# Graph attention on eight cores: low half of y's values on GpSimd, y's row sums on VectorE, x ahead of y in the ramp

## The chip, the cores and the metric

The kernel runs on all eight cores of one Trainium2 chip. The metric is the device time of the slowest core in microseconds. Before the change it is 75.15 us, the median of three runs (74.81 to 75.88 us).

## The reference

`x` is 4096 x 128, `y` is 4096 x 128, `adj` is a 4096 x 4096 matrix of zeros and ones. In short:

```python
h      = relu(layernorm(x))
cos    = l2norm(h) @ l2norm(y).T                # 4096 x 4096
P      = softmax(cos + (1 - adj) * -1e10)       # over y's rows
result = x + 0.5 * (P @ y) + 0.5 * h
```

A cosine is at most 1, so the kernel takes the exponential without subtracting a maximum, multiplies by `adj`, and divides by the row's sum at the end.

## The kernel before, in words

Each core has 512 rows of x (four tiles of 128) and all of y (32 tiles of 128 rows). Scores are held transposed: a tile t is 128 rows of y by the core's 512 rows of x. Every product is taken in 16-bit halves: a factor is split into a high half and a low half, and three of the four products are summed in PSUM.

**Ramp.** x is loaded, its mean is taken off, negatives are cut, its rows are scaled to length one (`unit_x`), turned by TensorE and split into `xt_hi` and `xt_lo`. y goes the same way, in batches of four tiles: squares (`y_squares`), a floor under their row sums (`y_floor`, line 396), the power -1/2 on GpSimd (`y_scales`, 220), the scaled rows (`to_unit`, 227), transposes on TensorE (`turn`), the high half on ScalarE (`y_hi`) and the low half on VectorE (`y_lo`). The values, y itself times `y_scale`, are split likewise: `v_hi` on ScalarE, `v_lo` on VectorE (407). `y_scale` comes from a bound on the largest row of y. For tiles 0 to 15 the bound takes the row sums; tiles 16 to 23 and 24 to 31 are each squared whole in one instruction (lines 357 and 469), and the sum of all their squares stands for them. The maximum goes through VectorE, one TensorE matmul (630), VectorE (482) and GpSimd (258).

**Loop.** For tile t: TensorE forms the scores (three matmuls of 512 columns; lines 554, 557, 560), ScalarE takes the exponential in place (314), VectorE multiplies by `adj` (418), ScalarE writes `w_hi` (325), VectorE writes `w_lo` (425), and TensorE adds the weighted values into two banks (four rows of tiles, three matmuls each; 585, 587, 588). For the 14 even tiles from 4 to 30 there is no VectorE mask: GpSimd computes `absent` (244) and a fourth matmul (564) adds a large negative score to each absent pair.

**Order.** Every engine has its own queue, written out by hand, and semaphores between them. TensorE's step t is: scores of tile t + 5, `turn` in every fourth step up to 20, values of tile t. The scores have five banks, so those of tile t + 5 wait for `w_lo` of tile t. VectorE's step t is: mask of t, `w_lo` of t - 2, then what is listed for that step: late squares, floors, `y_lo`, `v_lo`. Tiles 16 to 31 are squared a second time in the loop, one tile at a time, for their row sums: eight on ScalarE, eight on VectorE, in the steps of `LATE_STEPS`. GpSimd's loop has no wait on the step as such: it runs until a semaphore holds it. It adds y up, four tiles at a time (`fold`, line 239), for the small term that TensorE adds near the end (601), in which every pair has a tiny weight.

SyncE issues all loads at the start: x in two, y in five pieces (tiles 0-3, 4-7, 8-15, 16-23, 24-31), then adjacency in sixteen pieces of two tiles.

## Time and profile before

| | before |
|---|---|
| median of three runs | 75.15 us |
| the profiled execution | 75.2 us |
| its span on the slowest core (core 5) | 73.4 us |
| spans of the eight cores | 71.6 to 73.4 us |
| TensorE busy | 59.8 us, 82% |
| VectorE busy | 61.1 us, 83% |
| ScalarE busy | 53.5 us, 73% |
| GpSimd busy | 46.9 us, 64% |

The span runs from the first to the last instruction of a core; what the execution has beyond it lies around the program. Busy time is a union of intervals, so overlapping instructions count once. A matmul's duration in the rows is longer than its distance to the next one, because matmuls are pipelined: the distances between starts give the rate. The same holds in a small way for VectorE, where the next instruction starts about 0.08 us ahead of the end shown.

### The profile page before, as it was taken

To read this page: it belongs to the slowest core of one execution; us is meant where nothing else is said; L and a number is where in the kernel's file an instruction comes from. 1 tells how busy PE (TensorE), PEld (TensorE's weight loads), DVE (VectorE), ACT (ScalarE), POOL (GpSimd) and SP (SyncE) were. 2 spreads that over 40 slices of the span, in tenths; PEclk is the share of its full clock that TensorE was granted. 3 is DMA by queue.
4 is the path that set the end of the run, shared out by engine and by line. 5 is a ranking of instruction groups with operands and counts; after the bars stand their busy time and mean duration, and the time that the engine had idled before them with its cause. 6 is when DMAs were issued, how large, how long until landed. Compare 5 with 4: busy or idle time off the path is not lost.

```text
span 73.4 us, 1607 instructions; the slowest of 8 cores (71.6 to 73.4 us)
## 1 busy us (share of the span) xinstructions
PE 59.8 (82%) x549; PEld 40.6 (55%) x549; DVE 61.1 (83%) x138; ACT 53.5 (73%) x135; POOL 46.9 (64%) x61
## 2 busy tenths in 40 slices
PE   0399009999868899999899979998999999999910
PEld 0132007372455657767566847784668678689900
DVE  0391286984999999999999999999999999999460
ACT  6156194967859995999797599969986988994000
POOL 5705825895733993499959928995999999800000
PEclk9999975558999999999999999999999999999999
DMA  0979999999999989999300000000000000000012
GB/s 10 198 163 201 283 310 406 388 388 342 362 275 335 324 272 391 379 359 333 132 33 0 0 0 0 0 0 9 4 0 0 0 0 0 9 0 0 0 58 89
DMA packets 3608, 11.11 MB, mean 151 GB/s; under 512 B 400, under 2 KB 912, under 8 KB 3600
## 3 DMA queue, kind: packets, MB, share of 16 engines
q1 hardware_dynamic: 3600, 11.01, 46.4%
q8 instruction: 4, 0.07, 0.4%
q14 instruction: 4, 0.03, 0.2%
HBM read 10.75 MB, written 0.26 MB: 150 GB/s over the span
## 4 chain that ended last, share of the span: by engine, by line
PE 37%; DVE 26%; ACT 13%; DMA 10%; issue 7%; SPq 2%; DVEq 0%
DMA y_sb<-y 10%; DVE w_lo L425 10%; DVE squares_y L387 7%; PE scores L554 6%; DVE scores L418 6%; ACT w_hi L325 6%; PE sums L585 5%; PE scores L557 5%; PE sums L587 5%; PE scores L560 5%; PE sums L588 5%; ACT scores L314 3%; PE scores L564 2%; PE turned L596 2%; PE scores L615 1%
## 5 line engine op out<-in xcount | busy, mean ns | idle before, releaser
L587 PE MATMUL sums<-v,w_hi 128*128 128x128 f16 x128 | 23.5, 222 | 0.0
L585 PE MATMUL sums<-v,w_hi 128*128 128x129 f16 x128 | 23.5, 220 | 0.0
L588 PE MATMUL sums<-v,w_lo 128*128 128x129 f16 x128 | 23.4, 219 | 0.0
L425 DVE SCALAR_TENSOR_TENSOR w_lo<-scores,w_hi 128x512 f16<-128x512 f32 x32 | 21.4, 678 | 0.3 <-ACT w_hi L325 0.2
L314 ACT ACTIVATE scores<-scores 128x512 f32<-128x512 f32 x32 | 19.0, 594 | 2.4 <-PE scores L560 1.3
L325 ACT ACTIVATE w_hi<-scores 128x512 f16<-128x512 f32 x32 | 18.9, 598 | 1.1 <-DVE scores L418 1.1
L554 PE MATMUL scores<-xt_hi,yt_hi 128*128 128x512 f16 x32 | 13.0, 405 | 3.3 <-DVE w_lo L425 2.7
L224 POOL TENSOR_TENSOR unit_scale_y<-floored_y,neg_half 128x4 f32<-128x4 f32 (+1 forms) x9 | 9.3, 1041 | 8.8 <-DVE floored_y L399 8.8
L587 PEld LDWEIGHTS sums<-v,w_hi 128*128 128x128 f16 x128 | 12.5, 97 | 2.6
L585 PEld LDWEIGHTS sums<-v,w_hi 128*128 128x128 f16 x128 | 12.4, 97 | 2.6
L557 PE MATMUL scores<-xt_lo,yt_hi 128*128 128x512 f16 x32 | 12.7, 398 | 0.0
L244 POOL TENSOR_SCALAR absent<-adj 128x512 bf16<-128x512 f32 x14 | 10.9, 781 | 2.9 <-DMA adj<-adj_t 2.9
L588 PEld LDWEIGHTS sums<-v,w_lo 128*128 128x128 f16 x128 | 12.7, 99 | 0.0
L560 PE MATMUL scores<-xt_hi,yt_lo 128*128 128x512 f16 x32 | 12.6, 395 | 0.0
L418 DVE TENSOR_TENSOR scores<-scores,adj 128x512 f32<-128x512 f32 x18 | 12.3, 687 | 0.1
L239 POOL TENSOR_TENSOR y_fold<-y_fold,y_sb 128x512 f32<-128x512 f32 x8 | 10.1, 1263 | 0.1
L387 DVE CUSTOM_DVE_ANT_0 squares_y<-y_sb 128x128 f32<-128x128 f32 x14 | 8.6, 630 | 1.7 <-DMA y_sb<-y 1.7
L409 DVE SCALAR_TENSOR_TENSOR v<-y_sb,y_scale,v 128x512 f16<-128x512 f32 (+2 forms) x9 | 8.9, 996 | 0.0
L233 POOL TENSOR_TENSOR unit_y<-y_sb,unit_scale_y 128x512 f32<-128x512 f32 (+1 forms) x8 | 7.9, 988 | 0.6
L299 ACT ACTIVATE squares_y<-y_sb 128x128 f32<-128x128 f32 x18 | 5.6, 310 | 3.0 <-DMA y_sb<-y 2.8
L305 ACT CAST yt_hi<-turned 128x512 f16<-128x512 f32 x7 | 4.1, 586 | 3.6 <-PE turned L596 3.6
L607 PE MATMUL scores<-warm 128*128 128x512 f16 x10 | 4.1, 592 | 3.1 <-DMA x_sb<-x 3.1
(79 smaller groups left out, 77.8 us busy)
## 6 DMA issues: line engine op xcount, KB each, us to landing
adj<-adj_t SPq DMA_DIRECT2D x16, 512.0 KB, 17.0
y_sb<-y SPq DMA_DIRECT2D x3, 512.0 KB, 9.0
y_sb<-y SPq DMA_DIRECT2D x2, 256.0 KB, 5.5
x_sb<-x SPq DMA_DIRECT2D x2, 128.0 KB, 2.2
out<-result SPq DMA_DIRECT2D x2, 128.0 KB, 1.8
```

The lines of the kernel that those rows point to most:

```text
L244: pool.tensor_scalar(absent[:, i, :], adj[:, t, :], -1.0, 1.0, ALU.add, ALU.mult).then_inc(absent_done, 1)
L314: act.activation(weights_of(t), scores[t % SLOTS][:], ACT.Exp, scale=1.0 / SCALE ** 2).then_inc(exp_ready, 1)
L325: act.activation(w_hi[:, t % W_SLOTS, :], weights_of(t), ACT.Copy, scale=PSCALE).then_inc(hi_ready, 1)
L387: dve.tensor_tensor_reduce(squares_y[:, t, :], y_sb[:, t, :], y_sb[:, t, :], SCALE ** -2, 0.0, ALU.mult, ALU.add, row_sumsq(t, t + 1)).the ...
L418: dve.tensor_tensor(weights_of(t), weights_of(t), adj[:, t, :], ALU.mult).then_inc(masked, 1)
L425: dve.scalar_tensor_tensor(w_lo[:, t % W_SLOTS, :], weights_of(t), PSCALE, w_hi[:, t % W_SLOTS, :], ALU.mult, ALU.subtract).then_inc(lo_re ...
L554: pe.matmul(s[:], yt_hi[:, tile], xt_hi[:], start=True, stop=False)
L557: pe.matmul(s[:], yt_hi[:, tile], xt_lo[:], start=False, stop=False)
L560: last = pe.matmul(s[:], yt_lo[:, tile], xt_hi[:], start=False, stop=t not in WALL_STEPS)
L585: pe.matmul(bank[:, o:o + ACC_W], hi, high, start=(t == 0 and j % PER_BANK == 0), stop=False, skip_group_check=True)
L587: pe.matmul(bank[:, o:o + D], hi, low, start=False, stop=False, skip_group_check=True)
L588: return pe.matmul(bank[:, o:o + ACC_W], lo, high, start=False, stop=(t == MT - 1), skip_group_check=True)
```

## The change

It has three parts.

1. Low half of the values. For batches 1 to 7, `v_lo` on VectorE goes. GpSimd writes y times `y_scale` into a new tile `scaled_y` and subtracts the high half from it, in two instructions with a semaphore between. ScalarE's `v_hi` of a batch moves two steps earlier, to step 4b - 1. Batch 0 stays as it was.
2. Sum of y's rows. GpSimd's eight folds and the clearing of `y_fold` go. VectorE sums eight tiles at a time with a reduce that reads y at a stride of one tile's row (512 bytes), in steps 7, 14, 17 and 20. GpSimd still adds the four parts.
3. Ramp and norms. In the ramp VectorE and ScalarE finish x's rows before the squares of y's tiles 4 to 15. The squares of tiles 16 to 31, which the bound needs anyway, are kept, and their row sums are taken from them with two reduces of 1024 columns in steps 5 and 11. The sixteen second squarings go. Powers are taken for eight tiles at once for tiles 8 to 31.

```diff
-ACT_TILES = (0, 1, 2, 3, 4, 5, 8, 9, 10, 11) + tuple(range(EARLY_TILES, MT, 2))
-DVE_TILES = tuple(t for t in range(MT) if t not in ACT_TILES)
+ACT_TILES = (0, 1, 2, 3, 4, 5, 8, 9, 10, 11)
+DVE_TILES = tuple(t for t in range(EARLY_TILES) if t not in ACT_TILES)
-FLOOR_GROUPS = ((0, 4), (4, 8), (8, 16), (16, 20), (20, 24), (24, 28), (28, 32))
-SCALE_GROUPS = ((0, 2), (2, 4), (4, 8), (8, 12), (12, 16), (16, 20), (20, 24), (24, 28), (28, 32))
+FLOOR_GROUPS = ((0, 4), (4, 8), (8, 16)) + LATE_GROUPS
+SCALE_GROUPS = ((0, 2), (2, 4), (4, 8), (8, 16)) + LATE_GROUPS
-LATE_STEPS = (6, 7, 10, 11, 14, 15, 18, 19)
-FLOOR_STEPS = (8, 12, 16, 20)
+LATE_STEPS = (5, 11)
+FLOOR_STEPS = (6, 12)
-SCALE_STEPS = (4, 9, 13, 17, 21)
-FOLD_STEPS = (10, 12, 15, 18, 20, 23, 25, 27)
+SCALE_STEPS = (8, 14)
+FOLDS = 4
+FOLD_STEPS = (7, 14, 17, 20)
...
 GpSimd
-            def fold(b):
-                pool.wait_ge(folded, b + 1)
-                pool.tensor_tensor(y_fold[:], y_fold[:], batch(y_sb, b), ALU.add).then_inc(folded, 1)
+            def v_low(b):
+                pool.wait_ge(v_hi_done, b + 2)
+                if b > 1:
+                    pool.wait_ge(v_low_done, b - 1)
+                pool.tensor_scalar(scaled_y[:], batch(y_sb, b), y_scale[:, 0:1], 0.0, ALU.mult,
+                                   ALU.add).then_inc(scaled_done, 1)
+                pool.wait_ge(scaled_done, b)
+                pool.tensor_tensor(batch(v, b)[:, :, D + 1:VW], scaled_y[:], batch(v, b)[:, :, 0:D],
+                                   ALU.subtract).then_inc(v_low_done, 1)
...
+                if t % BATCH == 3 and t + 1 < MT:
+                    v_low((t + 1) // BATCH)
                 if t in SCALE_STEPS:
                     y_scales(SCALE_STEPS.index(t) + 4)
-                if t in FOLD_STEPS:
-                    fold(FOLD_STEPS.index(t))
...
 ScalarE, ramp
-            y_squares(0, 6)
-            deviations(1)
-            y_squares(6, 9)
+            y_squares(0, 4)
             act.wait_ge(x_scale_done, 1)
             (unit_x of tile 3)
-            y_squares(9, 10)
+            deviations(1)
...
-                y_squares(10 + i, 11 + i)
+                y_squares(4 + 4 * i, 8 + 4 * i)
 ScalarE, loop
-                if t in LATE_STEPS:
-                    y_squares(*late_tiles(t))
-                if t % BATCH == 1:
-                    v_hi(t - 1, t - 1 + BATCH)
+                if t % BATCH == 3 and t + 1 < MT:
+                    v_hi(t + 1, t + 1 + BATCH)
...
 VectorE
+            def late_sumsq(group):
+                t0, t1 = LATE_GROUPS[group]
+                dve.tensor_reduce(sumsq_y[:, t0:t1], squares_y[:, t0:t1, :], AX.X, ALU.add).then_inc(y_late_sumsq, 1)
+            def fold(i):
+                tiles = slice(i * MT // FOLDS, (i + 1) * MT // FOLDS)
+                dve.tensor_reduce(y_fold[:, i, :], y_sb[:, tiles, :].rearrange("p t d -> p d t"), AX.X,
+                                  ALU.add).then_inc(folded, 1)
 ramp
             y_floor(0)
-            y_squares(0, 14)
             (unit_x of tiles 0 to 2, unit_y of tiles 0 and 1)
-            y_floor(1)
-            y_squares(14, 16)
+            y_squares(0, 8)
             (xt_lo, then yt_lo of each half of batch 0; between the halves:)
+                if i == 0:
+                    y_squares(8, 14)
+            y_floor(1)
+            y_squares(14, 16)
             y_floor(2)
 loop
                 if t in LATE_STEPS:
-                    y_squares(*late_tiles(t))
+                    late_sumsq(LATE_STEPS.index(t))
                 if t in FLOOR_STEPS:
+                    dve.wait_ge(y_late_sumsq, FLOOR_STEPS.index(t) + 1)
                     y_floor(FLOOR_STEPS.index(t) + 3)
-                if t % BATCH == 1:
-                    v_lo(t - 1, t - 1 + BATCH, t // BATCH + 2)
+                if t in FOLD_STEPS:
+                    fold(FOLD_STEPS.index(t))
 TensorE
-                elif t == 1 or t % BATCH == 0:
-                    pe.wait_ge(v_ready, t // BATCH + 2)
+                elif t == 1:
+                    pe.wait_ge(v_ready, 2)
+                elif t % BATCH == 0:
+                    pe.wait_ge(v_low_done, t // BATCH)
```

## Rows read from the trace of the kernel before

**Rows 1.** Stretches of core 5: length, busy us (instructions) per engine, TensorE clock, DMA share, GB/s.
```profile
10.00:15.00 5.00, 3.92 (x13) 2.31 (x14) 4.37 (x19) 3.97 (x15) 2.90 (x3) 0.52 1.02 392
30.00:40.00 10.00, 9.61 (x99) 6.70 (x98) 10.00 (x19) 9.53 (x25) 8.50 (x9) 1.00 0.57 202
55.00:65.00 10.00, 10.00 (x108) 7.30 (x107) 9.99 (x16) 8.62 (x17) 8.54 (x9) 1.00 0.01 2
```
**Rows 2.** Waits: who waited for whom, total us, times, longest us.
```profile
POOL unit_scale_y L224 <- DVE floored_y L399: 8.8, 7, 2.3
PEld scores L554 <- DVE w_lo L425: 4.2, 8, 1.2
```
**Rows 3.** Two of VectorE's groups, 23 to 53.1 us: busy us, mean ns | idle before.
```profile
L387 DVE CUSTOM_DVE_ANT_0 squares_y<-y_sb 128x128 f32<-128x128 f32 x8 | 6.7, 834 | 0.0
L409 DVE SCALAR_TENSOR_TENSOR v<-y_sb,y_scale,v 128x512 f16<-128x512 f32 x5 | 5.7, 1144 | 0.0
```
**Rows 4.** VectorE in order of time, in the loop: start, us, what.
```profile
25.51 1.55 DVE L409 SCALAR_TENSOR_TENSOR v<-y_sb,y_scale,v 128x512 f16<-128x512 f32 x1
...
29.38 0.28 DVE L387 CUSTOM_DVE_ANT_0 squares_y<-y_sb 128x128 f32<-128x128 f32 x1
...
33.62 1.34 DVE L387 CUSTOM_DVE_ANT_0 squares_y<-y_sb 128x128 f32<-128x128 f32 x1
...
52.49 0.67 DVE L425 SCALAR_TENSOR_TENSOR w_lo<-scores,w_hi 128x512 f16<-128x512 f32 x1
53.09 1.04 DVE L409 SCALAR_TENSOR_TENSOR v<-y_sb,y_scale,v 128x512 f16<-128x512 f32 x1
```
**Rows 5.** TensorE in order of time: end of warm-up, then steps 19, 20, and the last matmul.
```profile
10.89 1.09 PE L615 MATMUL scores<-ident,unit_x 128*128 128x128 f32 x4 [3.68 <-DVE unit_x L450]
...
53.22 0.39 PE L554 MATMUL scores<-xt_hi,yt_hi 128*128 128x512 f16 x1
...
54.79 0.39 PE L554 MATMUL scores<-xt_hi,yt_hi 128*128 128x512 f16 x1
...
55.45 0.60 PE L596 MATMUL turned<-ident,unit_y 128*128 128x128 f32 x4
55.88 0.22 PE L585 MATMUL sums<-v,w_hi 128*128 128x129 f16 x1
...
56.57 0.38 PE L554 MATMUL scores<-xt_hi,yt_hi 128*128 128x512 f16 x1
...
69.72 0.22 PE L588 MATMUL sums<-v,w_lo 128*128 128x129 f16 x1
```
**Rows 6.** The ramp in order of time, VectorE's rows, one of ScalarE's, then GpSimd's.
```profile
10.46 0.67 DVE L450 TENSOR_SCALAR unit_x<-relu,unit_scale_x 128x128 f32<-128x128 f32 x3
...
13.97 1.22 DVE L469 CUSTOM_DVE_ANT_0 squares_y<-y_sb 128x1024 f32<-128x1024 f32 x1
...
18.66 0.69 DVE L425 SCALAR_TENSOR_TENSOR w_lo<-scores,w_hi 128x512 f16<-128x512 f32 x1 [0.17 <-ACT w_hi L325]
19.27 1.09 DVE L409 SCALAR_TENSOR_TENSOR v<-y_sb,y_scale,v 128x128 f16<-128x128 f32 x2
...
21.63 0.69 DVE L425 SCALAR_TENSOR_TENSOR w_lo<-scores,w_hi 128x512 f16<-128x512 f32 x1
...
18.55 0.91 ACT L308 ACTIVATE v<-y_sb,y_scale 128x128 f16<-128x128 f32 x2
...
11.69 1.01 POOL L224 TENSOR_TENSOR unit_scale_y<-floored_y,neg_half 128x4 f32<-128x4 f32 x1 [2.10 <-DVE floored_y L399]
...
14.14 1.91 POOL L224 TENSOR_TENSOR unit_scale_y<-floored_y,neg_half 128x4 f32<-128x4 f32 x1 [0.34 <-DVE floored_y L399]
...
17.97 0.55 POOL L258 TENSOR_TENSOR y_scale<-ymax_all,neg_half 128x1 f32<-128x1 f32 x1 [0.80 <-DVE ymax_all L482]
```
**Rows 7.** GpSimd in the loop: groups from 24 to 70 us, and one absence behind its load.
```profile
L239 POOL TENSOR_TENSOR y_fold<-y_fold,y_sb 128x512 f32<-128x512 f32 x8 | 10.1, 1263 | 0.1
L233 POOL TENSOR_TENSOR unit_y<-y_sb,unit_scale_y 128x512 f32<-128x512 f32 x5 | 5.2, 1039 | 0.4
...
22.57 0.62 POOL L244 TENSOR_SCALAR absent<-adj 128x512 bf16<-128x512 f32 x1 [1.58 <-DMA adj<-adj_t]
```

More of the change, by code:

```diff
@@ L120, in build @@
         out_scale = sb("out_scale", [P, 1])
-        y_fold = sb("y_fold", [P, BATCH, D])
+        scaled_y = sb("scaled_y", [P, BATCH, D])
+        y_fold = sb("y_fold", [P, FOLDS, D])
         y_total = sb("y_total", [P, ACC_W])
@@ L152, in build @@
         y_sumsq_act, y_sumsq_dve, y_scales_done = sem("y_sumsq_act"), sem("y_sumsq_dve"), sem("y_scales_done")
+        y_late_sumsq = sem("y_late_sumsq")
         y_unit_dve = sem("y_unit_dve")
@@ L159, in build @@
         v_hi_done, v_ready = sem("v_hi_done"), sem("v_ready")
+        scaled_done, v_low_done = sem("scaled_done"), sem("v_low_done")
         folded, total_done = sem("folded"), sem("total_done")
@@ L172, in weights_of @@
             return scores[t % SLOTS][:]
-        def late_tiles(t):
-            t0 = EARLY_TILES + 2 * LATE_STEPS.index(t)
-            return t0, t0 + 2
         def row_sumsq(t0, t1):
@@ L216, in _ @@
             pool.memset(tiny[:], TINY).then_inc(consts_ready, 1)
-            pool.memset(y_fold[:], 0.0).then_inc(folded, 1)
             pool.memset(y_total[:, D:ACC_W], float(M // P)).then_inc(consts_ready, 1)
@@ L274, in _ @@
                                        ALU.pow).then_inc(half_rstd_done, 1)
-            half, folds = BATCH, BATCHES + 1
+            half, folds = FOLDS, FOLDS
             while half > 1:
```

## The prediction

> **What bounds the kernel now.** I began with the stretch table [rows 1]. From 30 to 40 us VectorE is busy for all 10.00 us and TensorE for 9.61; from 55 to 65 us TensorE is busy throughout. The reader is to see two regimes: VectorE sets the pace until about 53 us, then TensorE. The wait table says the same from the other side [rows 2]: TensorE's score matmuls wait 4.2 us for w_lo, VectorE's last step on a tile, while GpSimd waits 8.8 us for the floored sums, so it has room. In [rows 3] I looked for what VectorE does beside its tile work between 23 and 53.1 us: eight squarings of 128 columns at a mean of 834 ns, and five low halves of values at 1144 ns. The same squaring takes 0.28 us at 29.38 and 1.34 us at 33.62 [rows 4]: the long ones stand where GpSimd is inside an instruction that reads SBUF. Masks and w_lo, with one operand in PSUM, take 0.67 to 0.69 us wherever they stand. So much of what the change takes off VectorE is blocking, not arithmetic.
>
> **The frame of the sum.** On the slowest core w_lo of tile 19 starts at 52.49 and the next instruction could start at 53.09; the score matmul that it releases starts at 53.22, and from there TensorE runs without a hole to its last matmul at 69.72 [rows 4, 5]. Whatever moves the 53.22 moves the end; the 3.7 us behind 69.72 (normalising and storing) stay. A step of TensorE costs, from starts in [rows 5], 1.57 us with a wall matmul (53.22 to 54.79), 1.78 us with transposes and no wall (54.79 to 56.57), so about 1.34 us with neither (the four transposes are 0.43 us).
>
> **Removed from VectorE before 53.09.** Durations overlap the next start by about 0.08 us. Eight squarings: 8 x (0.834 - 0.08) = 6.0 us, with their accumulator reads some 6.15. Low halves: those of steps 5, 9, 13 and 17, four of the five in the group (the fifth starts at 53.09 and lies behind the point). The first holds 1.55 - 0.08 = 1.47 us, the other three 0.97 us each, like the fifth: 4.4 us [rows 3, 4]. Two of four floors fall: 0.14 us. Sum 10.7 us.
>
> **Added to VectorE before 53.09.** Two dense row sums of 1024 columns. The nearest row is the dense squaring of 1024 columns: 1.22 us, 1.14 to the next start [rows 6]; 2 x 1.15 = 2.3 us. Four strided sums of 1024 columns each, in steps 7, 14, 17 and 20, all ahead of w_lo of tile 19. No row shows VectorE reading with a jump of 512 bytes at each element. Below they cost what the dense one does, 1.15 us; above, what the same additions cost on GpSimd, two folds of 1.26 us each, 2.5 us [rows 7]. The two ends are equally far in kind (right engine and wrong stride, right additions and slower engine), so I take the middle, 1.85 us, and keep both ends: 4 x 1.85 = 7.4 us. The Trainium skill (Vector Engine (DVE) Microarchitecture Reference, section 5.2 Measured stream behaviour on trn2) gives about 1.73 ns a column when a source hops at every element, plus some 75 ns an instruction: an estimate of 1.85 us for 1024 columns, which would leave the sum as it is; it speaks against the change as far as this is 1.6 times the dense price, and no row here shows it.
>
> **The start of the loop.** Today x's scaled rows wait on VectorE behind the squares of tiles 12 and 13 and start at 10.46 us [rows 6]. With x first they start near 7.4, when the first floors are done, and the turned x and y arrive some 2.5 us earlier. But the loop does not start from there. It starts from y_scale, which stands on GpSimd behind the powers of tiles 8 on and to_unit(2). Floor group 1 now comes behind xt_lo, two yt_lo and the squares of tiles 12 and 13: xt_lo ends near 10.5, the squares of 12 and 13 near 11.3, and the floor near 11.8 instead of 11.6. GpSimd follows: power 11.9 to 12.9, to_unit(1) to 14.0. The long squaring on VectorE can't have its turn while that reads, nor can the power that follows run beside the long squaring: today that power takes 1.91 us instead of 1.01 for just this reason [rows 6]. One end is that the squaring goes first, 14.0 to 15.1; then the power of eight values (0.55 us for one, 1.01 us for four, so some 1.6 us for eight) to 16.7, to_unit(2) to 17.8, y_scale 17.8 to 18.4. It starts at 17.97 today: 0.1 us is won. What today stands ahead of the first low half, w_lo of tile 0 at 18.66, is done sooner, because tile 2's scores are. So the first low half starts 0.45 us behind y_scale (v_hi of the first tile, about half of the 0.91 us that two take), at 18.85 instead of 19.27, and w_lo of tile 1 at 21.2 instead of 21.63: 0.4 us earlier. Bounds: 0.4 us later, if the power gets in ahead of the squaring and pushes the maximum back, and 1.0 us earlier, if the two miss each other.
>
> TensorE's clock was at 0.52 of full from 10 to 15 us, its level of 1.2 GHz for most of the stretch, after 3.7 us without work [rows 1, 5]. The gap would now be short. I count nothing for it: the scores of tiles 0 and 1 are not what y_scale waits for.
>
> **Sum.** w_lo of tile 19 is done at 53.09 - 0.4 - 10.7 + 2.3 + 7.4 = 51.7 us. VectorE is then so close to TensorE that it once waits for the turned y (yt_lo in step 20 wants to start at 48.2, transposes and ScalarE's copy end at 48.4): 0.3 us, 52.0. TensorE alone, from 21.8 us (w_lo of tile 1 done) with nine steps of 1.57, nine of 1.34 and four times 0.43 us, would reach step 19 at 49.7; with some 1.6 us of waiting for w_lo in steps 3 to 7, where VectorE's queue is fullest, at 51.3. It is not the later one. 53.22 becomes 52.0: 1.2 us less. The profiled execution took 75.2 us at a span of 73.4; 74.0 us. The median of the runs shown is 75.15, so no correction is due.
>
> **Costed at nothing.** ScalarE loses eight squarings of 0.3 us; it isn't the bound from 30 to 40 us, and TensorE covers it. v_hi moves two steps earlier and stands ahead of exp of tile 4 by 0.6 us, at a time when VectorE sets the pace. Should that cover go, it is 0.6 us once. No DMA is moved. GpSimd loses folds of 8 x 1.26 = 10.1 us and gains seven low halves as two instructions, one like absent (0.62 us) and one like a fold (1.26 us), with a semaphore between: 7 x 1.95 = 13.7 us [rows 7]. It has the room by its waits [rows 2]. Queued behind low half 1 stand the absences of tile 12 and to_unit(3): low half 1 can't start before absent number 3, whose adjacency lands at 22.57 [rows 7], so 23.2 to 25.1, absence to 25.8, to_unit(3) to 26.8; TensorE asks for it at 27.2. Covered by 0.4 us. What is late next is to_unit(4) behind the power of eight values, by my count 0.3 to 0.8 us early.
>
> **Rivals.**
> - *Strided sums at the dense price.* For it: VectorE's other operations cost their column count. Then VectorE falls behind only in steps 3 to 7 (some 0.75 us) and TensorE sets the end. Steps 1 to 26 are 13 x 1.57 + 13 x 1.34 + 5 x 0.43 = 40.0 us, what follows them is 4.4 us (69.72 less 65.3, the steps from 54.79 on counted the same way): 21.8 + 0.75 + 40.0 + 4.4 = 66.95 instead of 69.72, 2.8 us less: 72.4 us.
> - *Strided sums at the upper end, 2.5 us.* They stand in VectorE's queue ahead of w_lo in steps 7, 14, 17 and 20, while VectorE sets the pace: 4 x 0.68 = 2.7 us more than forecast, 53.22 becomes 54.7: 76.7 us, slower than before. From 2.15 us apiece on nothing is gained. Against it: a whole column every 2.4 ns is slower than any VectorE row.
> - *GpSimd becomes the bound.* If the subtraction with 16-bit operands takes twice a fold, 2.5 us, to_unit(3) ends at 28.1 and the transposes wait 0.6 to 0.7 us in step 4, and again behind the power in step 8; later 6.0 us of work in four tiles meet 6.2 us of TensorE's, so nothing is caught up. About 0.9 us beyond forecast: 74.9 us. For it: the margins of 0.4 us, and adjacency that lands at other times on other cores. Against: unit_y, with as many columns, takes 1.04 us.
>
> **How the numbers follow.** Forecast 0.43 (73.3 to 74.7 us: the start's bounds), dense price 0.27, upper end 0.14, GpSimd 0.16. The range 71.8 to 76.2 us takes in the dense case with a start 0.5 us better, and the GpSimd case with its stalls doubled; it leaves out most of the upper end. Two per cent is 1.5 us, about what can be told from no change: faster means below 73.65. That is nearly all of the dense case and a third of the forecast: 0.40. Slower means above 76.65: half of the upper end and a little of the GpSimd case, 0.10. Same: 0.50.
>
> **What would show it.** The strided reduce's mean duration: 1.9 us, or 1.2, or 2.5. VectorE busy without a gap until step 20 in the forecast; gaps from step 10 on in the dense case. Waits of TensorE for w_lo near 3 us rather than 4.2; a wait of turned for unit_y of more than a few tenths is the GpSimd rival. Squares and low halves of 1.3 us gone from VectorE. y_scale at 17.5 to 18.4 us. The forecast is wrong if y_scale moves by over 1 us, or if the strided sums lie outside 1.6 to 2.1 us.

## The result, and the profile after

The changed kernel takes 75.93 us (median of 20 runs, 75.49 to 77.02 us), the kernel before beside it 75.36 us. The ratio is 1.0123, with a 95% interval of 1.0091 to 1.0154: 1.2% slower, where 74.0 us had been forecast. The time lies inside the range given (71.8 to 76.2 us), but on the wrong side of the kernel before. The profiled execution took 77.0 us, the longest of the twenty, at a span of 75.2 us on its slowest core, core 4; the other seven have 73.0 to 74.4 us, and over the twenty executions the slowest core's span has a median of 74.1 us. Core 4 is a case of its own (below), so most rows here are core 6's, whose span is 73.0 us. Ratios, here and below, leave out executions in which one die's cores ran longer at a lower clock or that lay over 1.5% above the fastest, while the medians are of all executions, so the two need not agree to the last digit.

The groups of the page of the changed kernel (core 4): what the change added.

```profile
L246 POOL TENSOR_SCALAR scaled_y<-y_sb,y_scale 128x512 f32<-128x512 f32 x7 | 4.9, 696 | 10.8 <-ACT v L314 10.8
...
L249 POOL TENSOR_TENSOR v<-scaled_y,v 128x512 f16<-128x512 f32 x7 | 7.9, 1129 | 0.6
...
L421 DVE TENSOR_REDUCE y_fold<-y_sb 128x128 f32<-128x1024 f32 x4 | 7.7, 1934 | 0.0
```

The strided sum takes 1.93 us, 1.86 us to the next start, where 1.85 had been taken from between 1.15 and 2.5. The two instructions of a low half take 0.70 and 1.13 us, where 0.62 and 1.26 had been taken.

The stretches of core 6, to be read beside [rows 1]: length, busy us (instructions) of TensorE, its weight loads, VectorE, ScalarE and GpSimd, then TensorE's clock, DMA share, GB/s.

```profile
20.00:27.00 7.00, 5.94 (x61) 3.89 (x60) 6.86 (x14) 6.94 (x14) 5.34 (x8) 1.00 0.99 332
30.00:40.00 10.00, 9.13 (x95) 6.49 (x95) 10.00 (x15) 7.81 (x15) 8.26 (x10) 1.00 0.58 198
55.00:65.00 10.00, 9.89 (x111) 7.46 (x112) 7.39 (x13) 8.17 (x16) 6.18 (x8) 1.00 0.01 2
```

The two regimes are still there: VectorE is busy for all of 30 to 40 us and TensorE less than before (9.13 against 9.61 us); behind that TensorE is full. VectorE now has 2.6 us of slack from 55 to 65 us, where it had none. So VectorE's work became less where it isn't the bound, and not where it is.

Core 6's waits: TensorE still waits for `w_lo` as before (4.5 us against 4.2 us in [rows 2], where about 3 us had been forecast), and GpSimd waits for `v_hi` where it waited for floors. The forecast's sign of a late GpSimd, transposes that wait for `unit_y` in the loop, is on no core of the changed kernel; before, such a wait of 0.3 to 0.9 us stood in step 4 on four cores.

```profile
POOL scaled_y L246 <- ACT v L314: 10.9, 5, 3.5
...
PEld scores L569 <- DVE w_lo L437: 4.5, 8, 1.0
```

**One measure for all kernels.** The prediction's frame was the path from `w_lo` of tile 1 to `w_lo` of tile 19 on VectorE. I call it the stretch, from the end of the one to the end of the other, an end being the moment when the next instruction could start, and give the median of the eight cores. It is read from one trace of each kernel, to about 0.1 us. Behind it nothing differs: from the score matmul of step 19 to TensorE's last matmul it is 16.5 us before and after.

| | stretch starts | ends | length |
|---|---|---|---|
| before | 21.74 | 52.24 | 30.38 |
| changed | 21.80 | 53.39 | 31.49 |

Nowhere in this stretch did VectorE idle before, and for 0.18 us on six of eight cores now (longer on cores 3 and 4). Its contents on the one core that was the slowest before, core 5, each instruction counted to the next start (so the 0.2 us more in the row of masks and w_lo are waits of about 0.01 us each; the instructions take as long as before):

| core 5, us | before | forecast | changed |
|---|---|---|---|
| squarings with reads | 6.15 | 0 | 0 |
| low halves | 4.38 | 0 | 0 |
| dense sums | 0 | 2.3 | 2.24 |
| strided sums | 0 | 7.4 | 7.42 |
| late floors | 0.28 | 0.14 | 0.98 |
| masks and w_lo | 16.77 | 16.77 | 16.98 |
| yt_lo, two small ones | 3.27 | 3.27 | 3.28 |
| idle | 0 | 0.3 | 0.18 |
| sum | 30.85 | 30.2 | 31.08 |

### The profile page after: what moved, and what is told of

It reads as the page before. It is cut to its first block, busy times and chain, and to the rows that moved or that the text cites. A ratio compares the mean times of both kernels' runs of the same rounds, so it can differ in the third digit from the quotient of the medians.

```text
span 75.2 us, 1578 instructions; the slowest of 8 cores (73.0 to 75.2 us)
## 1 busy us (share of the span) xinstructions
PE 61.0 (81%) x549; PEld 41.1 (55%) x549; DVE 58.2 (77%) x119; ACT 52.1 (69%) x119; POOL 44.5 (59%) x63
## 4 chain that ended last, share of the span: by engine, by line
PE 61%; DMA 19%; SPq 7%; issue 4%; DVE 3%; POOL 1%; ACT 1%; DVEq 0%
DMA adj<-adj_t 19%; PE sums L604 9%; PE sums L602 9%; PE sums L605 9%; PE scores L569 8%; PE scores L575 8%; PE scores L572 8%; PE scores L579 5%; PE turned L613 4%; SPq L195 3%; SPq L189 3%; PE sums L618 1%; SPq L193 1%; DVE w_lo L437 1%; POOL absent L239 1%
## 5 line engine op out<-in xcount | busy, mean ns | idle before, releaser
L602 PE MATMUL sums<-v,w_hi 128*128 128x129 f16 x128 | 24.1, 224 | 0.0
L604 PE MATMUL sums<-v,w_hi 128*128 128x128 f16 x128 | 24.1, 225 | 0.0
L605 PE MATMUL sums<-v,w_lo 128*128 128x129 f16 x128 | 24.0, 222 | 0.0
L239 POOL TENSOR_SCALAR absent<-adj 128x512 bf16<-128x512 f32 x14 | 8.7, 620 | 5.0 <-DMA adj<-adj_t 5.0
L246 POOL TENSOR_SCALAR scaled_y<-y_sb,y_scale 128x512 f32<-128x512 f32 x7 | 4.9, 696 | 10.8 <-ACT v L314 10.8
L223 POOL TENSOR_TENSOR unit_scale_y<-floored_y,neg_half 128x8 f32<-128x8 f32 (+2 forms) x6 | 7.3, 1235 | 2.2 <-DVE floored_y L401 2.2
L249 POOL TENSOR_TENSOR v<-scaled_y,v 128x512 f16<-128x512 f32 x7 | 7.9, 1129 | 0.6
L579 PE MATMUL scores<-absent,wall 128*128 128x512 bf16 x14 | 5.8, 412 | 2.8 <-POOL absent L239 2.8
L421 DVE TENSOR_REDUCE y_fold<-y_sb 128x128 f32<-128x1024 f32 x4 | 7.7, 1934 | 0.0
L613 PE MATMUL turned<-ident,unit_y 128*128 128x128 f32 x28 | 5.2, 316 | 2.6 <-POOL unit_y L232 2.6
```

Source lines behind the costliest of these rows:

```text
L239: pool.tensor_scalar(absent[:, i, :], adj[:, t, :], -1.0, 1.0, ALU.add, ALU.mult).then_inc(absent_done, 1)
L579: last = pe.matmul(s[:], wall[:], absent[:, WALL_STEPS.index(t), :], start=False, stop=True)
L602: pe.matmul(bank[:, o:o + ACC_W], hi, high, start=(t == 0 and j % PER_BANK == 0), stop=False, skip_group_check=True)
L604: pe.matmul(bank[:, o:o + D], hi, low, start=False, stop=False, skip_group_check=True)
L605: return pe.matmul(bank[:, o:o + ACC_W], lo, high, start=False, stop=(t == MT - 1), skip_group_check=True)
```

## The experiments

All edits are to the changed kernel. Ratios are to the kernel before, run beside it. The theory at the start was that VectorE's stretch sets the end, that the strided sums are what fills it, and that the floors had become dear; the rival, that GpSimd's queue, now with the low halves, holds TensorE.

**Read without the jumps.** The sums take eight columns that lie together, so they are the wrong sums of the right size.

```diff
-  y_sb[:, tiles, :].rearrange("p t d -> p d t")
+  y_sb[:, tiles, :].rearrange("p t (g k) -> p (t g) k", k=M // P // FOLDS)
```

> The changed kernel with one edit: each of the four sums on VectorE reads the same 1024 numbers in the order in which they lie, and adds runs of eight. The sum of y's rows is then another number; the work and its place in the queue are as before. Theory A (VectorE's queue between w_lo of tile 1 and w_lo of tile 19 sets the end, and the stride makes the four sums long): each sum falls from 1.93 to about 1.2 us, the stretch from 31.5 to about 29.6 us (TensorE then sets its pace), and the time from 75.7 to about 73.8 us. Theory B (the start of the loop or GpSimd's queue sets the end): the sums get shorter and the time stays within 0.4 us of the changed kernel's.

74.25 us, ratio 0.989 [0.983, 0.996]; stretch 29.03 us, with 1.2 us of idle time in it on the median core. The expectation of theory A, 73.8 us, was 0.4 us too low; theory B fell. One group of VectorE, core 0:

```profile
L421 DVE TENSOR_REDUCE y_fold<-y_sb 128x128 f32<-128x1024 f32 x4 | 4.8, 1206 | 0.0
```

The jump of 512 bytes costs 0.73 us a sum, 2.9 us in all; the stretch shrinks by 2.5 us and the time by 1.7 us. The rest becomes idle time: VectorE is then no longer the only bound.

**The sums elsewhere.** Two of the four are moved behind `w_lo` of tile 19.

```diff
-FOLD_STEPS = (7, 14, 17, 20)
+FOLD_STEPS = (15, 19, 23, 27)
```

> The changed kernel with the four strided sums in steps 15, 19, 23 and 27 instead of 7, 14, 17 and 20; the same instructions. Theory A: two of the four leave the stretch up to w_lo of tile 19 and the others fall where VectorE has caught up; the stretch is about 29.6 us and the time about 73.7 us, like the dense kernel, though no instruction is shorter. Theory B: no change, 75.3 to 76.1 us. A third outcome, in which VectorE's later steps become the bound: between the two.

74.21 us, 0.986 [0.981, 0.991]; stretch 28.83 us. On four of the eight cores it is 28.0 us, alike within 0.02 us. That is the bound of TensorE alone that the prediction had worked out from step lengths (27.9 us, from 21.8 to 49.7).

**The sums back on GpSimd**, eight folds in the steps of before, parts 1 and 3 kept.

```diff
-FOLD_STEPS = (7, 14, 17, 20)
+FOLD_STEPS = (10, 12, 15, 18, 20, 23, 25, 27)
+ pool.tensor_tensor(y_fold[:], y_fold[:], batch(y_sb, b), ALU.add)
- dve.tensor_reduce(y_fold[:, i, :], ...)
```

> The changed kernel with the sum of y's rows back on GpSimd as eight folds in its old steps; low halves, row sums and ramp as changed. Theory A (the strided sums are what makes the change slow): the stretch loses 7.4 us and TensorE sets the pace, 73.7 to 74.3 us. Rival (with 10 us of folds beside 13 us of low halves GpSimd becomes the bound, which is why the sums had to move): TensorE waits for turned y or for low halves, 75 us or more.

74.19 us, 0.987 [0.979, 0.996]; stretch 28.61 us. So parts 1 and 3 alone are worth 1.3%, and part 2, as placed, costs all of it and 1.2% more. That it isn't worth more than the late sums has its reason in idle time: VectorE idles 3.9 to 5.4 us in the stretch, behind ScalarE: somewhat over half of it for `w_hi`, and most of the rest for ScalarE's copies of what TensorE turned. TensorE is taken to be the bound here, with its 28.0 us as the floor. GpSimd, with folds and low halves both, holds it a little: on core 4 the transposes wait 0.43 us for `unit_y` at 28.52.

**The low halves back on VectorE** (part 1 undone).

```diff
- v_low((t + 1) // BATCH)            # GpSimd
+ v_lo(t - 1, t - 1 + BATCH, t // BATCH + 2)   # VectorE, steps 4b + 1
```

> The changed kernel with the low halves of batches 1 to 7 back on VectorE in steps 5, 9, ... 29 and v_hi in its old steps; strided sums, row sums and ramp as changed. Theory A: the stretch gets four low halves of some 1.0 us and loses up to 1 us of blocked floors, so 34.4 us and about 78.6 us in all. Theory B (GpSimd's 13 us of low halves or their waits set the end): 75 us or less.

79.02 us, 1.048 [1.043, 1.052]; stretch 33.97 us. Two groups of core 0, 21 to 56 us:

```profile
L413 DVE SCALAR_TENSOR_TENSOR v<-y_sb,y_scale,v 128x512 f16<-128x512 f32 x5 | 4.9, 987 | 0.0
L399 DVE TENSOR_SCALAR floored_y<-sumsq_y 128x8 f32<-128x8 f32 x2 | 0.3, 154 | 0.0
```

The low halves are worth 2.5 us of stretch. They hold 3.1 to 4.1 us of it, but the two floors, 154 ns each here (on two of the eight cores one of them takes 0.4 and 0.6 us), become dear once the low halves are on GpSimd: part of the gain is handed back there.

**The second squarings back** (that part of 3 undone: `LATE_STEPS`, `FLOOR_STEPS`, `SCALE_STEPS` and the groups as before).

```diff
-LATE_STEPS = (5, 11)
-FLOOR_STEPS = (6, 12)
-SCALE_STEPS = (8, 14)
+LATE_STEPS = (6, 7, 10, 11, 14, 15, 18, 19)
+FLOOR_STEPS = (8, 12, 16, 20)
+SCALE_STEPS = (4, 9, 13, 17, 21)
```

> The changed kernel with the row sums of tiles 16 to 31 by second squarings again, as before the change (sixteen squarings, four floors, powers of four); low halves, strided sums and x-first ramp as changed. Theory A (VectorE's stretch sets the end): the stretch loses 2.3 us of row sums and some floor time and gains 5.7 to 6.5 us of squarings, so about 35 us instead of 31.5, and the time is about 79 us. Rival (the squarings were partly free, because they were long only where GpSimd blocked them): under 77 us.

78.54 us, 1.045 [1.038, 1.052]; stretch 32.53 us. Core 3, a group of VectorE from 22 to 54 us:

```profile
L395 DVE CUSTOM_DVE_ANT_0 squares_y<-y_sb 128x128 f32<-128x128 f32 x8 | 3.7, 459 | 0.0
```

The same eight squarings took 834 ns each in [rows 3]; over the eight cores the means are 783 to 878 ns before and 364 to 700 ns here. The instruction is the same and only the work beside it differs, so I put this down to what GpSimd does at the time. The stretch was expected at 35 us. The kernel is slower all the same, partly through waits: on core 3 the transposes of step 4 wait 1.77 us for `unit_y`. Why the span of its slowest core lies 2.5 us above that of its median core, where in the changed kernel it is 0.8 us, isn't explained. The expected loss and the measured one can't be compared term by term, since the edit also brings the powers of four back into GpSimd's loop.

**The ramp's order of before.**

```diff
-            y_squares(0, 8)
...
-            y_floor(1)
-            y_squares(14, 16)
+            y_squares(0, 14)      # ahead of unit_x
+            y_floor(1)            # ahead of xt_lo
+            y_squares(14, 16)
```

> The changed kernel with the ramp's order of before on VectorE and ScalarE (squares of tiles 6, 7, 12 and 13 ahead of x's scaled rows, first transposes about 2.5 us later); the loop as changed. Theory A1 (y_scale sets the start, and x first neither helps nor hurts): the time stays within 0.4 us of the changed kernel's, w_lo of tile 1 ends at 21.8 us in the median of the cores as now. Theory A2 (x first delays the second floor, and with it GpSimd's chain to y_scale, by some tenths): 0.3 to 0.8 us faster. Theory A3 (x first does win something that the loop hides): slower by 0.3 to 1 us.

76.24 us, 1.014 [1.011, 1.018], not told from the changed kernel's 1.012. But the stretch starts at 22.18 us against 21.80 with x first (before: 21.74). One trace is a coarse measure here: in the nine kernels with the changed kernel's ramp the medians lie from 21.2 to 22.0 us, and that of the old order lies outside. So x first does start the loop earlier, by some tenths, and something else in part 3 takes them: see the start of the loop, below.

**The two late floors on GpSimd.**

```diff
+                if floors > 3:
+                    pool.wait_ge(y_late_sumsq, floors - 3)
+                    pool.tensor_scalar(floored_y[:, t0:t1], sumsq_y[:, t0:t1], Y_FLOOR, 0.0, ALU.max, ALU.add)
-                if t in FLOOR_STEPS:      # VectorE
-                    ...
```

> The changed kernel with the two late floors (8 numbers each) taken by GpSimd ahead of its power instead of by VectorE; all else as changed. Theory A (VectorE's stretch up to w_lo of tile 19 sets the end, and the floors cost it 0.5 to 1.7 us because they are blocked while GpSimd is in an instruction): the stretch falls from 31.5 to 30.3 us and the time from 75.7 to about 74.7 us. Rival (the blocked time comes back elsewhere, since GpSimd's turn comes 0.3 us later): 75.3 to 75.9 us.

75.82 us, 1.004 [0.999, 1.008]; stretch 30.43 us, 1.06 us shorter. Two instructions on eight columns had cost 1.1 us. By the ratios 0.9% reach the end, 0.6 us. The stretch came out as theory A had it; the time, 75.8 us, lies in the rival's range, so not all of what was won there arrives.

**One wall matmul less, at tile 4,** with the late sums; and **`y_scale` first**, with the late sums.

```diff
-WALL_STEPS = (4, 6, 8, ...)
+WALL_STEPS = (6, 8, ...)
```

> The kernel with the late strided sums, and tile 4 masked on VectorE instead of by a wall matmul (13 walls, from tile 6 on). In the run of the late sums five cores waited 1 us and more for the adjacency of tile 4, and TensorE's clock stayed at half until 24 to 25 us; they ended about 2 us behind the others. Theory C (the wall of tile 4 holds TensorE's queue, and the gap keeps the clock low): no core has its clock at half after 20 us, spans are 69.5 to 71 us and the time falls from 74.2 to about 73 us. Rival D (the late adjacency itself holds these cores, at whatever instruction asks for it first): the wait moves to the absence of tile 6 or to the mask, and the time stays within 0.4 us.

74.08 us, 0.982 [0.976, 0.989]; stretch 29.38 us. Not told from the late sums alone, so rival D held. Long spells at half clock became rare with this edit: a mean granted clock under 0.935 over the whole span is on 1 of 32 cores of its four executions, against 10 of 32 with the late sums alone. The time did not follow.

```diff
-            y_scales(3)
-            to_unit(2)
             pool.wait_ge(ymax_done, 1)
             pool.tensor_tensor(y_scale[:], ...)
+            y_scales(3)
+            to_unit(2)
```

> The kernel with the late strided sums, and y_scale ahead of the powers of tiles 8 to 15 and of to_unit(2) in GpSimd's queue. Theory E (the start of the loop waits for y_scale, and y_scale for GpSimd's queue): y_scale starts near 16 us instead of 17.1 to 18.6, w_lo of tile 1 ends 0.8 to 1.2 us earlier, and the time falls by up to 1 us, less where the adjacency comes late. Rival F (loads and turned y set the start): y_scale moves and w_lo of tile 1 does not.

75.51 us, 1.005 [0.999, 1.010], 1.8% worse than the late sums alone, although the stretch starts at 20.59 instead of 21.42 us. Core 4 in order of time (start, us, what, [idle before]), GpSimd and then TensorE's first wall matmul:

```profile
16.78 0.56 POOL L262 TENSOR_TENSOR y_scale<-ymax_all,neg_half 128x1 f32<-128x1 f32 x1 [3.19 <-DVE ymax_all L496]
17.30 1.64 POOL L223 TENSOR_TENSOR unit_scale_y<-floored_y,neg_half 128x8 f32<-128x8 f32 x1
19.03 1.04 POOL L232 TENSOR_TENSOR unit_y<-y_sb,unit_scale_y 128x512 f32<-128x512 f32 x1
20.04 1.20 POOL L239 TENSOR_SCALAR absent<-adj 128x512 bf16<-128x512 f32 x2
...
20.80 0.59 PE L579 MATMUL scores<-absent,wall 128*128 128x512 bf16 x1 [2.62 <-POOL absent L239]
```

GpSimd stood still for 3.19 us ahead of `y_scale`, and the power and `to_unit(2)`, which could have filled this, came behind. Tile 4's wall matmul then waited 2.0 to 2.6 us for `absent` on every core, and on seven of the eight TensorE's granted clock was at 0.50 in a spell that ended between 23 and 26 us.

**Fewer walls.** With the folds on GpSimd, four wall tiles go back to masks; then also the floors on GpSimd; then also `y_scale` first.

```diff
-WALL_STEPS = (4, 6, 8, 10, 12, 14, 16, 18, 20, 22, 24, 26, 28, 30)
+WALL_STEPS = (6, 8, 10, 14, 16, 18, 22, 24, 26, 30)
```

> The kernel with the folds on GpSimd, and tiles 4, 12, 20 and 28 masked on VectorE: ten walls. VectorE idled 3.4 to 4.9 us in the stretch there. Theory G (TensorE now sets the pace): four wall matmuls of 0.22 us less, no wait for the adjacency of tile 4 on TensorE, 74.2 falls to about 73.0 us. Rival H (GpSimd's queue, by its turned y, sets the pace): four absences of 0.62 us fewer help it as much, and TensorE's waits for unit_y shrink from 2.8 us; the time falls too, so the waits tell them apart. Third: no gain, since what is won at the start waits for adjacency again.

> The same with the two late floors on GpSimd. VectorE has room, so its 0.5 to 1.3 us of blocked floors should be worth nothing now, and GpSimd's queue gets 0.3 us longer: Theory G expects 0.0 to 0.3 us either way; Rival H expects 0.2 us slower.

> The same with y_scale ahead of the powers of tiles 8 to 15 and to_unit(2) on GpSimd. With the wall of tile 4 gone nothing on TensorE waits for the absences that this delays before step 1. Theory E2: w_lo of tile 1 ends near 20.6 us in the median as in the earlier run with this edit, and 0.5 to 0.8 us of it reach the end: about 72.4 us. Rival: the turned y of batch 2 or the adjacency of tile 6 takes the place of the wall, and nothing is won.

76.69 us, 1.010 [1.001, 1.019]; 77.32 us, 1.027 [1.019, 1.034]; 76.91 us, 1.019 [1.011, 1.026]. All three expectations fell: less work on TensorE and GpSimd, and 2.5 us more than with 14 walls (2.3% by the ratios). Core 2 of the first in order of time, GpSimd and then TensorE:

```profile
26.51 0.62 POOL L244 TENSOR_SCALAR absent<-adj 128x512 bf16<-128x512 f32 x1 [3.00 <-DMA adj<-adj_t]
...
28.96 1.04 POOL L233 TENSOR_TENSOR unit_y<-y_sb,unit_scale_y 128x512 f32<-128x512 f32 x1
...
30.06 0.66 PE L618 MATMUL turned<-ident,unit_y 128*128 128x128 f32 x4 [2.31 <-POOL unit_y L233]
31.44 0.63 PE L574 MATMUL scores<-xt_hi,yt_hi 128*128 128x512 f16 x1
```

Four absences stand in GpSimd's queue ahead of its loop, and with these walls the fourth is tile 14's. Its adjacency lands at 26.5 us. Until then GpSimd stands still for 3.0 us, with the first low half and `to_unit(3)` behind it; TensorE waits 2.3 us for the latter (0.7 to 2.7 us on seven of the eight cores). The score matmul behind the wait takes 0.63 us instead of 0.39: from 31 to 34.4 us the granted clock is 0.50, its level of 1.2 GHz. It is the 0.4 us margin of the prediction at `to_unit(3)`, lost by a list of tile numbers.

That was a reading. The next four kernels tested it, with three absences ahead of the loop.

```diff
-WALLS_AHEAD = 4
+WALLS_AHEAD = 3
```

> Folds on GpSimd as before, walls on ten tiles (6, 8, 10, 14, ...), and three absences ahead of GpSimd's loop instead of four. The fourth is tile 14's, whose adjacency lands near 26.5 us. Queue theory (an absence that waits for its load holds the low half and to_unit(3) behind it): with three ahead, TensorE's step 4 falls from 4.5 us to 1.8 us on the cores where it was long, the stretch from w_lo of tile 1 to w_lo of tile 19 from 30.2 to 28 us, and the time from 76.7 to 74.0 us. Rival (ten walls are slower for another reason, VectorE masks four tiles more): the time stays at 76.7 us and the stretch at 30 us.

73.86 us, 0.977 [0.970, 0.984]: 2.8 us less than with four (3.3% by the ratios), and 2.3% faster than the kernel before. Stretch 28.02 us instead of 30.2. The same core and places:

```profile
24.40 0.62 POOL L244 TENSOR_SCALAR absent<-adj 128x512 bf16<-128x512 f32 x1 [1.19 <-DMA adj<-adj_t]
...
26.85 1.04 POOL L233 TENSOR_TENSOR unit_y<-y_sb,unit_scale_y 128x512 f32<-128x512 f32 x1
...
27.95 0.66 PE L618 MATMUL turned<-ident,unit_y 128*128 128x128 f32 x4 [0.29 <-POOL unit_y L233]
29.13 0.38 PE L574 MATMUL scores<-xt_hi,yt_hi 128*128 128x512 f16 x1
```

`unit_y` comes 2.1 us earlier, the wait is 0.29 us, and the clock is full. No core waits longer than 0.3 us there.

> Strided sums in steps 15, 19, 23, 27, and three absences ahead of GpSimd's loop. Queue theory: the fourth here is tile 10's, which lands at about 22.6 us, little later than the third, so 0.0 to 0.3 us is won: 74.0 us. Rival (the absences ahead of the loop always hold GpSimd): 73.5 us or less.

74.45 us, 0.973 [0.964, 0.982]. The ratio says 2.7% faster, but it rests on two executions, 73.4 and 73.79 us; the other two took 75.11 and 75.19 us, so it isn't told from the late sums alone. But the stretch now is 28.0 us on six cores and at most 28.4 on any, where it had been up to 30.4 us with four ahead, and the spans are 69.8 to 71.6 us. With so few runs I can't say how much of it is the edit, and how much adjacency that happened to land early.

> Strided sums in steps 15, 19, 23, 27, walls on ten tiles, three absences ahead of the loop. If TensorE sets the end once the sums are late, four wall matmuls less (0.23 us each, from 1.57 less 1.34) take 0.9 us off, and the wall of tile 4, which waited for its adjacency on four cores, is gone: 73.0 us. If VectorE is at its limit, its four more masks of 0.25 to 0.67 us cancel this: 74.2 us or more.

74.74 us, 0.990 [0.986, 0.994]; stretch 29.02 us with 0.17 us idle. Ten walls with the sums on VectorE: its masks in the stretch rise from 6.1 to 7.8 us, and it is the bound again. The expectation of 73.0 us fell, its alternative held. The best number of walls depends on who does the sums.

> Strided sums in steps 15, 19, 23, 27; y_scale on GpSimd ahead of the powers of tiles 8 to 15 and to_unit(2), and tile 4's absence right behind it. Queue theory: the start moves from 21.4 to 20.6 us as with y_scale first alone, and the wall of tile 4 no longer waits for to_unit(2) but for its adjacency (20.5 us) alone, if that has landed by then; the power and to_unit(2) queued behind the absence move later in turn. 73.6 us where adjacency lands before 19 us, 75.5 us as with y_scale first alone where the absence holds to_unit(2). Rival (the start doesn't matter): 74.2 us.

76.25 us (four executions, 75.16 to 76.44 us; no ratio), above both figures expected. On core 1 the absence waited 2.12 us for its load, the power and `to_unit(2)` started behind it at 20.25 and 21.97 us, TensorE waited 1.41 us for the absence and 0.77 us for `unit_y`, and its clock was at 0.50 from 14.7 to 28.4 us. Core 4 went the same way; on both VectorE idles 5 us in the stretch. An instruction that waits for a load stood ahead of work that could have run, with the same effect as above.

Last, the changed kernel itself with three absences ahead, and with the floors on GpSimd as well.

> The changed kernel with three absences ahead of GpSimd's loop, nothing else. The fourth (tile 10) waited for its adjacency about 1 us, ahead of the first low half and to_unit(3). If that is part of what was lost: 75.5 us, 0.3 to 0.5 us less than the 75.9 us of the changed kernel, and the stretch 31.0 instead of 31.5 us. Rival (VectorE alone sets the stretch, with no idle time of its own in it): 75.9 us, as before the edit.

> The same with the two late floors on GpSimd. If the blocked floors (0.5 to 1.7 us of VectorE) and the fourth absence are independent: 75.4 us, 0.4 us under the 75.8 us of the floors' move alone, and a stretch of 30.0 us. If GpSimd's extra work eats it: 75.8 us or more. The forecast's 74.0 us would need a stretch of about 29.5 us with the start at 21.3 us.

75.83 us, 1.004 [0.996, 1.011], and 75.13 us, 0.992 [0.989, 0.996]; stretches 31.07 and 30.42 us. By time the first isn't told from the changed kernel; its stretch is 0.4 us shorter, and what is gone from it is the part of the floors above 1.0 us. The two together turn the change into a gain of 0.8%, about half of the 1.5% that 74.0 us would have been.

## Why the prediction was wrong, step by step

**What held.** The frame: `w_lo` of tile 19 sets the end, and 16.5 us follow it in both kernels. The strided sums: 7.4 us. The dense sums: 2.25 us for 2.3. VectorE without a gap to step 20. The low half on GpSimd: 1.83 us for 1.88. TensorE's own bound: 28.0 us for 27.9. That the middle of two far bounds, 1.85 us, was right for the strided sum is luck as far as the rows went. The Trainium skill (Vector Engine (DVE) Microarchitecture Reference, section 5.2 Measured stream behaviour on trn2) has 1.73 ns a column for a source that hops at every element, from a bitwise program with hops of 4 KiB, and the estimate of 1.85 us that the prediction worked out from it agrees with the trace, 1.86 us to the next start. Dense it is 1.13 us, a factor of 1.65.

**Removed from VectorE: 10.7 us, of which 0.5 us were one core's luck.** The low halves hold 4.38 us on core 5 and 3.4 to 3.7 us on the seven other cores; the 1.47 us one (1.55 in [rows 4]) that I counted by itself is on core 5 alone. Squarings and floors differ too, 5.7 to 6.5 and 0.3 to 0.9 us, and the length was 30.85 us on core 5 and 30.38 on the median core. Taking the low halves away partly brings core 5 down to the others, while the changed kernel has a slowest core of its own, with another mishap. On the median core the removed terms come to 0.5 us less.

**Floors: 0.14 us gained by the text, 0.7 us lost on core 5.** The text had two of four floors fall. The two that stay became dear, 0.98 us on core 5 and 0.45 to 1.7 us on the eight cores. Four of the cores before had shown that it can happen: one floor takes 0.55 us there, and the four floors hold 0.8 to 0.9 us in all, where core 5 had 0.28. This is the step of the prediction that failed most clearly, and moving the floors away gave the 1.1 us of stretch back, 0.6 us of it at the end. Core 6 of the changed kernel in order of time, GpSimd's two rows and then VectorE's two:

```profile
26.25 0.62 POOL L239 TENSOR_SCALAR absent<-adj 128x512 bf16<-128x512 f32 x1
...
35.70 1.04 POOL L232 TENSOR_TENSOR unit_y<-y_sb,unit_scale_y 128x512 f32<-128x512 f32 x1
...
26.44 0.46 DVE L401 TENSOR_SCALAR floored_y<-sumsq_y 128x8 f32<-128x8 f32 x1
...
35.77 1.01 DVE L401 TENSOR_SCALAR floored_y<-sumsq_y 128x8 f32<-128x8 f32 x1
```

The second row of VectorE is an instruction that takes 0.15 us elsewhere. It starts 0.07 us behind `unit_y` and ends at 36.78, when `unit_y` does (36.74); the first ends at 26.90, the absence at 26.87. I had named blocking in the first paragraph and then priced it only for what the change removes. The Trainium skill (SBUF — State Buffer, section Who interferes with whom) says that a `tensor_scalar` on VectorE can enter a mode that takes the port pair shared with GpSimd, and then blocks in full, while `tensor_reduce` on trn2 never contends. The traces agree on both: floors from 0.15 to 1.0 us, the sums at 1.93 us wherever they stand. By the section's rule on two inputs in SBUF the removed low halves block as well, as they did (0.66 to 1.47 us for the same instruction). The rule names the floors too; how much they would cost had to come from the rows.

**Start of the loop: 0.4 us earlier forecast, 0.06 us later in the trace.** The size is near the noise of the measure: over the nine kernels with this ramp the median of 72 cores is 21.5 us, 0.2 us earlier than the one trace of before. What the order wins is in part lost again between the floors and `y_scale`, in one of two ways. Core 6 of the changed kernel, VectorE's long squaring and GpSimd's next three:

```profile
13.17 1.53 DVE L483 CUSTOM_DVE_ANT_0 squares_y<-y_sb 128x1024 f32<-128x1024 f32 x1 [0.91 <-DMA y_sb<-y]
...
13.57 2.62 POOL L223 TENSOR_TENSOR unit_scale_y<-floored_y,neg_half 128x8 f32<-128x8 f32 x1
16.27 1.04 POOL L232 TENSOR_TENSOR unit_y<-y_sb,unit_scale_y 128x512 f32<-128x512 f32 x1
17.27 0.56 POOL L264 TENSOR_TENSOR y_scale<-ymax_all,neg_half 128x1 f32<-128x1 f32 x1
```

The forecast had the squaring go first and the power follow in 1.6 us. The power takes 1.64 us alone in the loop, but here it starts 0.4 us behind the squaring and takes 2.62 us. The squaring wasn't waiting for GpSimd but for its load. So it is on three of the eight cores. On the other five the power takes 1.64 us as forecast, and on four of them `to_unit(2)` then runs beside the small VectorE instruction that prepares the maximum. Core 0, VectorE and then GpSimd:

```profile
15.74 0.96 DVE L493 TENSOR_SCALAR ymax_diag<-ident,ymax_p 128x128 bf16<-128x128 f32 x1
...
15.57 1.04 POOL L232 TENSOR_TENSOR unit_y<-y_sb,unit_scale_y 128x512 f32<-128x512 f32 x1
17.57 0.56 POOL L264 TENSOR_TENSOR y_scale<-ymax_all,neg_half 128x1 f32<-128x1 f32 x1 [0.95 <-DVE ymax_all L496]
```

`ymax_diag` takes 0.29 us on three of the other cores and 0.63 to 1.02 us on these four. It ends 0.08 us behind `unit_y`, like the floors, and GpSimd then stands still for 0.95 us until the maximum has come round. The power of eight has its own share: with the ramp's order of before it takes 2.54 us on all eight cores, the power of four there 1.91 us on seven, and the loop starts at 22.18 against 21.74 us; with x first and powers of four, in the kernel with the second squarings back, it starts at 21.22 us. No edit changed the power alone.

**TensorE's clock and the first wall, costed at nothing.** Core 4 of the changed kernel, TensorE in order of time:

```profile
18.09 0.38 PE L575 MATMUL scores<-xt_hi,yt_lo 128*128 128x512 f16 x1
21.29 0.59 PE L579 MATMUL scores<-absent,wall 128*128 128x512 bf16 x1 [2.83 <-POOL absent L239]
```

The same core from 20 to 27 us, in the columns of the stretches above:

```profile
20.00:27.00 7.00, 5.71 (x26) 3.53 (x27) 4.99 (x10) 3.75 (x7) 4.34 (x7) 0.52 1.04 334
```

The first absence waited for its adjacency until 20.53 us, TensorE was idle for 2.83 us, and then ran at 1.2 GHz until 27.1 us. VectorE idles 2.95 us in this core's stretch, which is 33.8 us long: this is why core 4 is the slowest in this execution. Core 3 is at half until 24.9 us; the other six are at full by 20.7 us.

The prediction counted nothing for the clock, in the thought that closing TensorE's long gap ([rows 5]) could only help. What x first did was to move the half-clock spell. In the two kernels with the ramp's order of before, sixteen cores in the traces, it lies between 9 and 17 us, ahead of the loop, or doesn't occur. In the ten kernels with x first, no other order moved in the ramp and 14 walls, it mostly starts behind 13 us, where TensorE now waits for `unit_y`, for the maximum and for `absent` (2.91, 1.49 and 0.97 us are examples of cores 0 and 6); it lasts until 23.5 us or later on 13 of their 80 cores. Executions without a trace bear this out. I call a mean granted clock under 0.935 over the whole span a long spell. The changed kernel has it on 25 of 160 cores, the ramp's order of before on none of 32, the kernel before on one of 456 (57 executions beside the experiments).

But the spell isn't what sets the changed kernel's time. In its twenty executions the slowest core is one with a long spell in five only, and the cores with one have a median span of 73.7 us, the others 73.4 us: in the changed kernel VectorE is the bound, which would cover a low clock of TensorE. With the sums late the medians are 72.2 and 70.6 us, and the slowest core has a long spell in all four executions. How much of that is the clock, and how much the late adjacency that goes with it, isn't separated: without the wall of tile 4 the long spells nearly went and the time stayed. Nor did the change only make one core worse: the median core's span goes from 72.7 to 73.4 us and the slowest one's from 73.6 to 74.1 us. Why the first wall matmul gets its adjacency late on some cores is open.

**The sum.** On the same core 5, step 19 came at 53.44 us instead of 52.0: start 0.4, floors 0.84, small waits around masks and `w_lo` 0.2, less 0.1 idle, which is 1.3 us. The last 0.1 us is a slip of the prediction's own: its 52.0 is the end of `w_lo` of tile 19, and it was set against 53.22, the start of the matmul 0.13 us behind. With the 0.5 us of core 5's luck that is 1.9 us; the miss is 2.1 us (1.2 gained by the forecast, 0.9 us lost by the ratio). The 0.2 us between them lie within the interval of the ratio. Of the terms the floors are shown by an edit of their own, the others are read from the traces. No rival had this: the dense price and the upper end were both excluded by 1.93 us, and the third, a GpSimd that holds TensorE, by transposes that never wait for `unit_y` in the loop. The chance of slower, 0.10, had little but the upper end behind it, and left out that small terms with one sign could add up to it.

## What to carry over

Price a term on the typical core, not on the slowest one: what made that core the slowest is luck that another core will have after the change. Where an edit moves work to GpSimd, price the small VectorE instructions that stay beside it as well as those that go, down to one of eight columns. And filler work belongs where its engine isn't the bound: the same four sums cost 2.5% in steps 7 to 20, against folds on GpSimd, and nothing that could be measured in steps 15 to 27. In a queue without waits on the step, don't put an instruction that waits for a load ahead of one that could run: one absence fewer was worth 2.8 us where that load was late, and nothing that could be measured where it wasn't.

## What the hardware showed that I had not expected

A reduce of 1024 columns at a stride of 512 bytes takes 1.93 us, dense 1.21 us, in each case nearly the same wherever it stands (1.90 to 1.97 and 1.20 to 1.22 us). A floor on eight columns takes 0.15 to 1.01 us in the changed kernel, and the two long ones shown end within 0.04 us of GpSimd's instruction. The squaring of 128 columns takes 783 to 878 ns on average beside GpSimd's folds and 364 to 700 ns beside its low halves, by core. A power of eight values a partition takes 1.64 us on GpSimd, 2.62 us beside the long squaring. Cores with a long spell at half clock had spans 1.6 us longer than the others with the sums late, and 0.3 us longer in the changed kernel, where VectorE is the bound.
